# Routing the last expert stage: 136 tiles of chosen rows through DRAM instead of all eight experts on all tokens

**Profiler page.** How to read it: one execution, slowest core, us unless ns; L and a number is a source line. 1 busy time by engine, 2 the same in 40 slices (tenths; PEclk the granted TensorE clock), 3 DMA queues, 4 the chain that set the end, 5 groups by cost and what they waited for, 6 DMA issues and landing times.

```text
span 3433.4 us, 42640 instructions
## 1 busy us (share of the span) xinstructions
PE 2952.8 (86%) x14713; PEld 1620.4 (47%) x14713; DVE 1856.2 (54%) x3943; ACT 1387.6 (40%) x2314; POOL 497.3 (14%) x508
## 2 busy tenths in 40 slices
PE   3789888888999998888888777777888999999999
PEld 2554444444444444444444344433443565666566
DVE  6741577676222114545454588867778444444444
ACT  2546444444233326555555533334444323232322
POOL 8810222222000000000000022232332000000000
PEclk8989999999999999999999998889999999999999
DMA  5400000000000000000000000000000100000000
GB/s 161 134 19 0 16 15 8 8 15 0 0 0 0 0 0 25 0 13 8 5 0 0 0 0 0 0 13 12 12 6 6 37 1 14 1 14 1 14 1 13
DMA packets 63991, 49.20 MB, mean 14 GB/s; under 512 B 20292, under 2 KB 52484, under 8 KB 63880
## 3 DMA queue, kind: packets, MB, share of 16 engines
q1 hardware_dynamic: 53504, 29.37, 3.1%
q0 software_dynamic: 2784, 9.96, 0.9%
q10 hardware_dynamic: 7592, 8.52, 0.8%
HBM read 39.45 MB, written 8.39 MB: 14 GB/s over the span
## 4 chain that ended last, share of the span: by engine, by line
PE 54%; issue 26%; DVE 9%; POOL 7%; ACT 3%; ACTq 1%; DMA 0%; POOLq 0%; DVEq 0%; SPq 0%
PE ps L1825 7%; PE ps L1818 7%; PE ps L1819 7%; PE ps L1018 6%; PE ps L1191 2%; PE ps L1192 2%; POOL arena L914 2%; PE ps L240 2%; POOL arena L774 2%; PE ps L1180 2%; PE ps L658 2%; PE ps L664 2%; PE ps L1026 2%; PE ps L1183 2%; POOL arena L1695 1%
## 5 line engine op out<-in xcount | busy, mean ns | idle before, releaser
L1845 ACT ACTIVATE arena<-ps 128x512 f32<-128x512 f32 x256 | 152.8, 597 | 491.1 <-PE ps L1818 491.1
L1890 DVE TENSOR_TENSOR arena<-ps,arena 128x512 f32<-128x512 f32 x256 | 177.0, 692 | 242.8 <-PE ps L1819 242.8
L1818 PE MATMUL ps<-arena 128*128 128x512 f32 x512 | 268.6, 607 | 2.8 <-DVE arena L1868 2.8
L1819 PE MATMUL ps<-arena 128*128 128x512 f32 x512 | 266.0, 602 | 0.0
L1825 PEld LDWEIGHTS ps<-arena 128*128 128x128 f32 x2048 | 233.7, 192 | 15.3 <-issue 15.3
L1825 PE MATMUL ps<-arena 128*128 128x128 f32 x2048 | 233.8, 275 | 0.0
L1018 PE MATMUL ps<-arena,w1e 128*128 128x512 f32 x512 | 230.6, 593 | 3.2 <-DVE arena L1101 3.2
L936 DVE TENSOR_REDUCE arena<-arena 128x8 f32<-128x512 f32 x256 | 163.0, 678 | 88.9 <-ACT arena L891 84.0
L267 DVE TENSOR_TENSOR arena<-ps,arena 128x512 f32<-128x512 f32 x128 | 82.3, 686 | 214.5 <-ACT arena L262 214.3
L1901 DVE SCALAR_TENSOR_TENSOR arena<-ps,arena 128x128 f32<-128x128 f32 x512 | 144.2, 344 | 98.4 <-PE ps L1825 98.4
L1104 DVE SCALAR_TENSOR_TENSOR arena<-ps,fold,arena 128x512 f32<-128x512 f32 x16 | 11.3, 747 | 304.2 <-ACT arena L1055 304.2
(11 more groups left out here) (290 smaller groups left out, 5750.2 us busy)
## 6 DMA issues: line engine op xcount, KB each, us to landing
arena<-ctxT SPq DMA_DIRECT2D x48, 256.0 KB, 2.8
arena<-in_upw POOLq DMA_DIRECT2D x9, 512.0 KB, 4.7
arena<-in_dnw POOLq DMA_DIRECT2D x9, 512.0 KB, 4.1
arena<-in_x SPq DMA_DIRECT2D x16, 256.0 KB, 4.6
arena<-in_ctx SPq DMA_DIRECT2D x16, 256.0 KB, 6.5
ctxT<-arena ACTq DMA_DIRECT2D x16, 256.0 KB, 5.8
out<-arena SPq DMA_DIRECT2D x16, 256.0 KB, 2.8
arena<-in_w SPq DMA_DIRECT2D x8, 256.0 KB
```

Source lines behind the costliest of these rows:

```text
L1818: pe.matmul(PA[u][:], we1[e // 2][:, e % 2, sl], xn4[u], start=True, stop=True).then_inc(b7["gate"], 1)
L1819: pe.matmul(PB[u][:], we3[e // 2][:, e % 2, sl], xn4[u], start=True, stop=True).then_inc(b7["up"], 1)
L1845: act.activation(sg3[u][:, k, :], PA[u][:], ACT.Silu).then_inc(b7["sg"], 1)
L1890: dve.tensor_tensor(h3[u][:, k, :], PB[u][:], sg3[u][:, k, :], ALU.mult).then_inc(b7["h"], 1)
```

**Timings so far.**

| | us |
|---|---|
| time, median of 3 runs (3431.58 to 3435.51) | 3435.03 |
| the profiled execution's span | 3433.4 |
| TensorE busy | 2952.8 (86%) |
| VectorE busy | 1856.2 (54%) |
| ScalarE busy | 1387.6 (40%) |
| GpSimd busy | 497.3 (14%) |
| first work of the last stage | 2670.8 |
| first gate matmul of the last stage | 2691.5 |

**Reference program.**

```python
x = x + jnp.tanh(g_xattn[3]) * _L3_xattn_ref(_layernorm(x), ctx_1024, ctx_1024, ...)
x = x + jnp.tanh(g_ffn[3]) * _L3_ffn_ref(_layernorm(x), gate_w, w1, w2, w3)   # the stage that changes

def _L3_ffn_ref(hidden_states, gate_w, w1, w2, w3):   # 8 experts, 2 chosen, D = 128, hidden 256
    x = hidden_states.reshape(-1, D)                  # 8192 tokens
    scores = jax.nn.softmax(x @ gate_w.T, axis=-1)
    top_scores, sel = jax.lax.top_k(scores, K)
    sel_flat = sel.T.reshape(-1)
    scores_flat = top_scores.T.reshape(-1)
    order = jnp.argsort(sel_flat, stable=True)
    tok_sorted = order % N
    scores_sorted = scores_flat[order]
    counts = jnp.bincount(sel_flat, length=E)
    x_sorted = x[tok_sorted]
    y = _grouped_swiglu(x_sorted, counts, w1, w2, w3) # silu(x w1[e]) * (x w3[e]) @ w2[e]
    weighted = y * scores_sorted[:, None]
    out = jnp.zeros((N, D), x.dtype).at[tok_sorted].add(weighted)
```

**Modification.** The last part no longer computes every expert on every token. Per pass of four chunks it normalises, ranks and picks as before, then counts on TensorE how many earlier tokens chose each expert, which gives each of a token's two copies a row in the DRAM tensor disp. Each expert has a region of 8192 rows there. A row holds the 128 normalised features, the row of ydst to which the result goes, and the token's weight. GpSimd writes them with 32 indirect DMAs of 128 rows per pass. disp is filled beforehand, at the end of the first attention part, with rows whose destination is out of bounds, so that the incomplete last tile of each expert writes nothing.

Then 136 tiles of 128 rows are worked in 68 groups of two. The start row of a tile and the offset of its weights are read into registers from tables. A tile is loaded, transposed, multiplied by its expert's two first matrices, transposed again, multiplied by the third, scaled by the weight, and scattered to ydst with an indirect DMA. At the end both halves of ydst are read back and added to the stream, which the pass has turned to token order. The diff, cut:

```diff
+ROW = 130
+WROW = 768
+TILES = 136
+REGION = B * S
+ROWS = E3 * REGION + 1024
+PREFILL = 4
...
+        disp = nc.dram_tensor("disp", (ROWS, ROW), F32).ap()
+        ydst = nc.dram_tensor("ydst", (2 * B * S, D), F32).ap()
...
             for u in U4:
                 act.wait_ge(spill0[u], 16 * STEPS4 + 16)
+            act.wait_ge(W["blank"], 16)
+            n = ROWS // 128 // PREFILL
+            blanks = disp.rearrange("(n p) f -> p n f", p=128)
+            for k in range(PREFILL):
+                act.dma_start(blanks[:, k * n:(k + 1) * n, :], blank[:].unsqueeze(1).to_broadcast([128, n, ROW])).then_inc(padded, 16)
...
+        RING = 4
+        early = quarters(0)
+        xin = [early[0].take(2 * ROW).rearrange("p (t f) -> p t f", t=2) for _ in range(RING)]
+        xT8 = [early[0].take(256) for _ in UU]
+        yrow = [early[2].take(256).rearrange("p (t f) -> p t f", t=2) for _ in range(RING)]
...
+        gate_bank = [ps[:, 2 * k:2 * k + 2, :] for k in UU]
+        hT_bank = [ps[:, 4 + k, :] for k in UU]
+        io_bank = [ps[:, 6 + k, :] for k in UU]
+        GROUPS = TILES // 2
...
         def l3f_sp(sp):
...
+            sp.wait_ge(*n7("tables", 1))
+            for k in UU:
+                sp.wait_ge(*n7("routed%d" % (k), 16 * 8 * NT * STEPS4 // 2))
+            for g in range(GROUPS):
+                r = g % RING
+                if g >= RING:
+                    sp.wait_ge(*n7("xT", g - RING + 1))
+                    sp.wait_ge(*n7("scattered%d" % (r), 32 * (g // RING)))
+                for t in (0, 1):
+                    row = sp.value_load(tile_row[0:1, 2 * g + t:2 * g + t + 1], min_val=0, max_val=ROWS - 128)
+                    sp.dma_start(xin[r][:, t, :], disp[bass.ds(row, 128), :]).then_inc(s7["landed%d" % (r)], 16)
+            for k in range(RING):
+                sp.wait_ge(*n7("scattered%d" % (k), 32 * (GROUPS // RING)))
+            for n in range(NCH):
+                k = n % 4
+                if n >= 4:
+                    sp.wait_ge(*n7("sum", 2 * (n - 3)))
+                for h, buf in ((0, first_y[k]), (1, second_y[k])):
+                    sp.dma_start(rows(buf, NT), ydst[8192 * h:8192 * h + 8192, :].rearrange("(p t) f -> p t f", p=128)[:, NT * n:NT * n + NT, :])\
+                      .then_inc(s7["y_in%d" % (k)], 16)
...
         def l3f_pool(pool):
+            pool.wait_ge(*n7("late", 16))
+            pool.wait_ge(padded, 16 * PREFILL)
+            for i in range(STEPS4):
+                b = i % 2
+                pool.wait_ge(*n7("placed", i + 1))
+                for k in range(4 * NT):
+                    for c in (0, 1):
+                        pool.indirect_dma_start(disp, bass.IndirectOffsetOnAxis(ap=place[b][c][:, k:k + 1], axis=0),
+                                                rowbuf[b][c][:, k, :], None, bounds_check=ROWS - 1, oob_is_err=False)\
+                            .then_inc(s7["routed%d" % (b)], 16)
+            for g in range(GROUPS):
+                r = g % RING
+                pool.wait_ge(*n7("y", g + 1))
+                for t in (0, 1):
+                    pool.indirect_dma_start(ydst, bass.IndirectOffsetOnAxis(ap=xin[r][:, t, 128:129].bitcast(I32), axis=0),
+                                            yrow[r][:, t, :], None, bounds_check=2 * B * S - 1, oob_is_err=False)\
+                        .then_inc(s7["scattered%d" % (r)], 16)
...
         def l3f_pe(pe):
...
+            def turn(g):
+                pe.wait_ge(*n7("landed%d" % (g % RING), 32 * (g // RING) + 32))
+                if g >= 2:
+                    pe.wait_ge(*n7("xTs", g - 1))
+                for t in (0, 1):
+                    last = pe.transpose(io_bank[g % 2][:, t * 128:(t + 1) * 128], xin[g % RING][:, t, 0:128], eye)
+                last.then_inc(s7["xT"], 1)
+
+            def hidden(g):
+                pe.wait_ge(*n7("xTs", g + 1))
+                if g >= 2:
+                    pe.wait_ge(*n7("h", g - 1))
+                for t in (0, 1):
+                    last = pe.matmul(gate_bank[g % 2][:, t, :], xT8[g % 2][:, t * 128:(t + 1) * 128], wall[:, bass.ds(where[g, t], 512)],
+                                     start=True, stop=True)
+                last.then_inc(s7["gu"], 1)
+
+            def turn_hidden(g):
+                pe.wait_ge(*n7("h", g + 1))
+                if g >= 2:
+                    pe.wait_ge(*n7("hTs", g - 1))
+                for t in (0, 1):
                     for k in (0, 1):
+                        last = pe.transpose(hT_bank[g % 2][:, (2 * t + k) * 128:(2 * t + k + 1) * 128], h8[g % 2][:, t, k * 128:(k + 1) * 128],
+                                            eye)
+                last.then_inc(s7["hT"], 1)
+
+            def result(g):
+                pe.wait_ge(*n7("hTs", g + 1))
+                if g >= 2:
+                    pe.wait_ge(*n7("y", g - 1))
+                for t in (0, 1):
+                    for k in (0, 1):
+                        last = pe.matmul(io_bank[g % 2][:, 256 + t * 128:256 + (t + 1) * 128], hT8[g % 2][:, (2 * t + k) * 128:(2 * t + k + 1) * 128],
+                                         wall[:, bass.ds(where[g, t] + 512 + k * 128, 128)], start=(k == 0), stop=(k == 1))
+                last.then_inc(s7["y_ps"], 1)
+
+            turn(0)
+            for g in range(GROUPS + 2):
+                if g < GROUPS:
+                    for t in (0, 1):
+                        where[g, t] = pe.value_load(tile_w[0:1, 2 * g + t:2 * g + t + 1], min_val=0, max_val=(E3 - 1) * WROW)
+                    hidden(g)
+                if 1 <= g <= GROUPS:
+                    turn_hidden(g - 1)
+                if g + 1 < GROUPS:
+                    turn(g + 1)
+                if g >= 2:
+                    result(g - 2)
...
         def l3f_act(act):
...
+            for g in range(GROUPS + 1):
+                if g < GROUPS:
+                    act.wait_ge(*n7("xT", g + 1))
+                    if g >= 2:
+                        act.wait_ge(*n7("gu", g - 1))
+                    act.activation(xT8[g % 2], io_bank[g % 2][:, 0:256], ACT.Copy).then_inc(s7["xTs"], 1)
+                if g >= 1:
+                    act.wait_ge(*n7("gu", g))
+                    if g >= 3:
+                        act.wait_ge(*n7("h", g - 2))
+                    act.activation(sg8[(g - 1) % 2], gate_bank[(g - 1) % 2][:, :, 0:256], ACT.Silu).then_inc(s7["sg"], 1)
+                if g >= 2:
+                    turned_hidden(act, g - 2)
+            turned_hidden(act, GROUPS - 1)
+            for n in range(NCH):
+                act.wait_ge(*n7("sum", 2 * n + 2))
+                act.dma_start(out_v[n], rows(x_res[:, n * CH:(n + 1) * CH], NT)).then_inc(s7["kept%d" % (n % 4)], 16)
+            for k in U4:
+                act.wait_ge(*n7("kept%d" % (k), 16 * NCH // 4))
...
         def l3f_dve(dve):
...
+            def scaled(g):
+                r = g % RING
+                dve.wait_ge(*n7("y_ps", g + 1))
+                if g >= RING:
+                    dve.wait_ge(*n7("scattered%d" % (r), 32 * (g // RING)))
+                for t in (0, 1):
+                    last = dve.tensor_scalar(yrow[r][:, t, :], io_bank[g % 2][:, 256 + t * 128:256 + (t + 1) * 128], xin[r][:, t, 129:130], None,
+                                             ALU.mult)
+                last.then_inc(s7["y"], 1)
+
+            for g in range(GROUPS + 2):
+                if g < GROUPS:
+                    dve.wait_ge(*n7("sg", g + 1))
+                    if g >= 2:
+                        dve.wait_ge(*n7("hT", g - 1))
+                    dve.tensor_tensor(h8[g % 2], gate_bank[g % 2][:, :, 256:512], sg8[g % 2], ALU.mult).then_inc(s7["h"], 1)
+                if g >= 2:
+                    scaled(g - 2)
+            for n in range(NCH):
+                k = n % 4
+                dve.wait_ge(*n7("y_in%d" % (k), 32 * (n // 4) + 32))
+                x_n = x_res[:, n * CH:(n + 1) * CH]
+                dve.tensor_tensor(x_n, x_n, first_y[k], ALU.add).then_inc(s7["sum"], 1)
+                dve.wait_ge(*n7("sum", 2 * n + 1))
+                dve.tensor_tensor(x_n, x_n, second_y[k], ALU.add).then_inc(s7["sum"], 1)
```

More of the change, by code:

```diff
@@ L73, in shape_constants, with late_constants @@
         k += part.shape[1]
-    pick = np.stack([np.tile((f == e)[:, None], (1, 128)) for e in range(E3)], 1)
-    return np.concatenate([p.astype(np.float32) for p in parts], 1), pick.reshape(128, E3 * 128).astype(np.float32), at
+    late, where, blank = late_constants()
+    for name, (lo, hi) in where.items():
+        at["late_" + name] = (lo, hi)
+    at["resident"] = (0, k)
+    at["late"] = (k, k + late.shape[1])
+    at["blank"] = (k + late.shape[1], k + late.shape[1] + ROW)
+    parts += [late, blank]
+    pick = np.stack([np.tile((f == e)[:, None], (1, 128)) for e in range(E3)], 1)
+    return np.concatenate([np.ascontiguousarray(p, np.float32) for p in parts], 1), pick.reshape(128, E3 * 128).astype(np.float32), at
+def late_constants():
+    f = np.arange(128)
```

(196 more changed lines are left out.)

42 lines of the change are left out of this document (16 added, 26 removed), and 3 rows, old and new, of the table past7.

**After the run.** The edit cost 9.6% of the run time.

The changed kernel takes 3764.9 us (median of 4 runs, 3762.28 to 3767.47) against 3435.27 before: 1.0957 times as long, 95% interval 1.0942 to 1.0973, 330 us more. It lies in the range of the prediction, 87 us above its number.

A forecast was written before the change was run, and what follows sets the result against it. The prediction took a slot's round trip through DRAM, paid in each of 68 passes, to bound the last stage. From its start at 2671 it summed 2671 + 25 + 160 + 762 + 45 + 15 = 3678 us, range 3500 to 3880.

The forecast's parts named there:

- TensorE's work falls to near 240 us: Last stage: 136 tiles replace all experts on all tokens, so TensorE has near 240 us of work and no longer sets the end.
- each pass pays one whole round trip: Tile loop: with four slots and turn ahead of result, each of 68 passes waits for one slot's way through DRAM.
- 11.2 us per pass and 762 us in all: Tile loop: the round trip from one turn to the next takes 11.2 us, 68 passes 762 us.
- The two scatters: Within a pass: two indirect scatters on GpSimd, issue to landing, estimated at 4.7 us from plain POOL-queue loads.
- The loads: Within a pass: two issues at 0.5 us and a landing of 2.6, together 3.2 us.
- The way from turn to the end of the scalings: Within a pass: ScalarE copy and Silu, VectorE product and two scalings, with semaphores 2.5 us.
- 128 scatters of about 1.25 us: Routing ahead of the loop: GpSimd issues 128 scatters one by one, about 1.25 us each as an estimate, 160 us.
- 25 us of the first routing step: Ahead of the loop, before the 128 scatters: the first routing step takes about 25 us.
- The read-back: Behind the loop: 8.4 MB are read back and added, about 45 us.
- 15 us for the fill and for tables: DRAM prefill of 34.6 MB falls where DMA is idle, so it and the tables cost 15 us.
- The way to the other side: Tile loop: cheap scatters landing in about 2 us, round trip 7, loop 476, time near 3350; faster had chance 0.13.

**Why the prediction was right on the side and the loop, and 87 us short.**

The main cause of the slower kernel is the loop over the 136 tiles: it takes 743 us, as long as the eight experts on all tokens that it replaces (742, with the later routing steps among them), and so pays for nothing of what the change adds elsewhere. TensorE was busy for 724 us there and is for 386 now, and the time stayed, because all but the first few of the 68 passes wait for one round trip of a buffer slot: result, scaling, scatter to DRAM, load from DRAM, turn (the transposes of the loaded tiles). With eight slots instead of four, and nothing else of the work changed, the loop took 252.5 us and the kernel 3282.8 us against 3764.9. The 330 us themselves are what stands outside the loop: 119 us in which the start of the kernel is held up, nearly all of it at the fill of the DRAM rows, 195 us of routing ahead of the loop where 21 us of a first step stood before, and 38 us of read-back behind it.

- That TensorE's work falls to near 240 us and no longer sets the end was right. In the run with eight slots, where it does set the pace, it is busy for 236 us. In the changed kernel its records come to 386 us, as they are longer at the granted clock of 0.71.
- That each pass pays one whole round trip, because the turn stands ahead of the result that frees the slot for the next, was right, and shown twice. With result and scaling put ahead, two passes share a round trip and the loop takes 542 us; with twice the slots the round trip is gone from the chain of waits.
- 11.2 us per pass and 762 us in all were forecast; measured are 11.08 and 743, as the first three passes have free slots and take 3 to 6 us. Single terms were less exact than their sum. The two scatters were put at 4.7 us from issue to landing, and took 0.98, 0.30 and 2.24, 3.5 together, behind 0.7 us of waiting for GpSimd to begin. The loads, two issues at 0.5 us and a landing of 2.6, were put at 3.2 together; with both issues in a row these terms make 3.6. They took 3.7: two register reads of SP from SBUF and two issues, and then 1.8 for the landing.
- The way from turn to the end of the scalings was summed over copy, Silu, product and two scalings, 2.5 us; it took 2.4. The sum left out that the scaling also waits for the result on TensorE: the product ended 2.33 us and the result 2.40 us after the start of the turn. By these records a shorter result or a shorter product alone would not have shortened the pass; no run took them apart.
- 128 scatters of about 1.25 us, 160 us, behind 25 us of the first routing step: close, though no row gave the 1.25. They follow one another every 1.28 us (0.98 busy and 0.30 between), 164 us, behind 25, and 6 us more pass until the last has landed and the first tile is loaded: 195 us, 10 more than the sum.
- The read-back was put at 45 us and took 38.5.
- 15 us for the fill and for tables, since the fill falls where DMA is idle: this is the step that failed. That no other transfer needed the queues said nothing of the engine that issues. ScalarE was held for 127 us at the issue of four fills of 8.65 MB, the second stage could not go on without it, and TensorE waited 111 us. With the fill cut to 13.3 MB the hold was 67.5 us and the kernel 62 us faster. The term was short by about 104 us; 10 us more of routing, 19 less of loop and 6 less of read-back bring that to about the 87 by which the forecast was short.
- The way to the other side, a round trip of 7 us and a time near 3350, had its scatters landing in about 2 us. They do land in 2.2. The round trip still was 11 us, as the landing is a fifth of it. A loop of 476 us in the sum of the forecast makes 3392, so the 3350 also needed about 42 us less elsewhere, which it did not name.

The Trainium skill, page "DMA: Bandwidth & Descriptors", section "Anatomy of one DMA — SWDGE (gpsimd) path", puts a DMA issued by GpSimd at about 2.0 us fixed, mostly the receipt at the target memory, plus its bytes over 436e3 per us. For 65 KB that makes an estimate of 2.15 us by the page; this trace has 2.24 from the start of the second scatter of a pass to its landing, so for an indirect scatter of 128 rows the trace agrees.

The cut matters for whether the idea pays. With eight slots alone the kernel took 3282.8 us (one run), 4.6% less than the 3441.05 of the kernel before on the same chip, and with eight slots and the smaller fill 3213.7 us (one run), 6.6% less; that fill leaves out rows that these inputs do not reach and others could. What was measured as slower is the way the tiles were buffered and the rows filled, not the choice of two experts out of eight. Of the 3213.7 us the routing still has 196, and for 165 of them GpSimd issues its 128 scatters (126 busy, 39 between them).

**What to carry to other kernels.**

For a ring of buffers that goes through memory, write down for one slot everything between two uses, with the engine's program order in it, and divide by the number of passes that overlap: 11 us of round trip over 3.7 us of work asks for more slots, and a ring of four in which turn runs ahead of result overlaps none. Moving work from a busy engine pays only up to the next chain, so price that chain first. A large transfer in an idle stretch is free only if the engine that issues it has nothing else to do: cut it to the rows that can be read, or give it to an engine that can stand still (no run here did the second).

**What the runs showed of the hardware.**

- The issue of a DMA on ScalarE's queue returned after 0.4 us for the first fill of 8.65 MB and after 39 to 45 us for the next three, about as long as one of them took to drain (the four landed within 177 us). In the two later kernels with the same fill the three took 44 to 50 us, and of nine fills of up to 1.6 MB the first returned after 0.4 us, the second after 4 and the others after 8 to 11. When the last issue returned, one to two transfers were under way.
- An indirect scatter of 128 rows occupied GpSimd for 0.98 us with 0.30 between two, and landed 2.2 to 2.3 us after its start, to either DRAM tensor (2.1 to 3.8 over all runs).
- A register read from SBUF took 0.27 us on SP and 0.30 on TensorE's queue, with 0.17 us of register work behind it. In the loop of eight slots TensorE did two of them per pass and was still busy for 94%.
- The granted clock followed TensorE's idle stretches: 0.71 over the loop with a wait of 4.6 to 7.1 us in nearly every pass, 0.77 where the waits came every second pass, 0.98 where there were none. Four gate and up records took 1.98 us at a granted clock of 1.00 (2.4 GHz) and 3.78 at 0.50 (1.2 GHz), right behind a wait.
